# First feed-forward phase: input and products transposed by DMA, half a rounding moved to ScalarE, row y ahead of the input chain, tiles unrolled

**Trace summary.** One profiled execution on the slowest core, in us unless ns is written; L12 is line 12 of the kernel. 1 busy time (PEld: TensorE's weight loads), 2 busy tenths in 40 slices (PEclk: granted clock), 3 DMA queues, 4 the chain that ended last, 5 costly groups with the idle time before them and its releaser, 6 DMA issues.

```text
span 1751.5 us, 29464 instructions
## 1 busy us (share of the span) xinstructions
PE 1670.3 (95%) x9988; PEld 1352.9 (77%) x9988; DVE 1283.5 (73%) x2805; ACT 1043.4 (60%) x2094; POOL 835.9 (48%) x870
## 2 busy tenths in 40 slices
PE   7999999899888999999999999999999999889997
PEld 6999999655456888988889888888888888744443
DVE  4333666488677687797878878778787777789996
ACT  4654555366566566675656656656576565556665
POOL 1111111255466546365453644635546354358886
PEclk9999999899998999999999999999999999899999
DMA  8754666522443211214212123131223311232121
GB/s 291 280 233 188 239 248 259 212 90 96 141 135 137 85 61 53 92 49 152 66 61 84 49 86 133 49 97 48 74 71 121 97 48 64 87 132 73 55 73 43
DMA packets 94082, 203.67 MB, mean 116 GB/s; under 512 B 8336, under 2 KB 42128, under 8 KB 89616
## 3 DMA queue, kind: packets, MB, share of 16 engines
q1 hardware_dynamic: 93968, 202.22, 33.0%
HBM read 157.23 MB, written 44.96 MB: 115 GB/s over the span
## 4 chain that ended last, share of the span: by engine, by line
PE 52%; DVE 7%; POOL 6%; issue 3%; ACT 1%; DVEq 0%; POOLq 0%
PE c_A L65 17%; PE c_D L65 8%; PE c_C L65 5%; PE c_B L65 5%; PE c_B L1468 3%; POOL d_h L1067 2%; PE c_C L1468 2%; PE c_C L1459 2%; PE c_D L1459 2%; PE d_ps L882 2%; PE c_A L1459 2%; PE c_B L1459 1%; DVE d_up L1136 1%; POOL d_x_res L1074 1%; DVE d_gate L1133 1%
## 5 line engine op out<-in xcount | busy, mean ns | idle before, releaser
L1635 ACT ACTIVATE c_probs<-c_probs,c_n_bias,c_q_scale 128x384 f32<-128x384 f32 (+1 forms) x256 | 192.5, 754 | 173.8 <-DVE c_n_bias L1903 172.0
L1774 POOL TENSOR_TENSOR c_k_sse<-c_k_ss,c_consts 128x2 f32<-128x2 f32 x64 | 12.5, 195 | 444.1 <-DVE c_k_ss L1858 444.0
L1914 DVE TENSOR_SCALAR c_probs<-c_probs,c_p_inv 128x384 f32<-128x384 f32 (+1 forms) x256 | 104.7, 452 | 4.6
L65 PE MATMUL c_D<-c_wq_hi,c_xnT_hi 128*128 128x512 f32 x256 | 105.8, 413 | 0.0
L65 PE MATMUL c_D<-c_wq_hi,c_xnT_lo 128*128 128x512 f32 x256 | 100.5, 392 | 0.0
L65 PE MATMUL c_D<-c_wq_lo,c_xnT_hi 128*128 128x512 f32 x256 | 99.8, 390 | 0.0
L1854 DVE TENSOR_TENSOR c_oT_lo<-c_A,c_oT_hi 128x512 fp32r<-128x512 f32 x64 | 44.2, 691 | 73.6 <-ACT c_oT_hi L1649 73.4
L65 PE MATMUL c_A<-c_probsT_hi,c_v_hi 128*128 128x512 f32 x224 | 89.5, 399 | 0.0
L65 PE MATMUL c_A<-c_probsT_lo,c_v_hi 128*128 128x512 f32 x224 | 89.0, 397 | 0.0
L65 PE MATMUL c_A<-c_probsT_hi,c_v_lo 128*128 128x512 f32 x224 | 88.9, 397 | 0.0
L1762 POOL TENSOR_TENSOR c_q_rows<-c_q_a,c_q_b 128x512 f32<-128x512 f32 x64 | 82.9, 1295 | 6.9 <-POOL c_q_b L1758 3.8
(11 more groups left out here) (301 smaller groups left out, 5866.9 us busy)
## 6 DMA issues: line engine op xcount, KB each, us to landing
a_ffn_raw<-in_ffn_w SPq DMA_DIRECT2D x8, 3072.0 KB, 17.2
a_ffn_raw<-in_ffn_w SPq DMA_DIRECT2D x8, 2496.0 KB, 10.7
c_raw_xn<-xnT SPq DMA_DIRECT2D x64, 256.0 KB, 3.3
c_raw_ctx<-in_ctxT SPq DMA_DIRECT2D x32, 512.0 KB, 4.8
c_x_res<-xw SPq DMA_DIRECT2D x32, 512.0 KB, 3.7
xw<-c_y SPq DMA_DIRECT2D x32, 512.0 KB, 3.2
ffn_ternary<-a_ffn_out SPq DMA_DIRECT2D x4, 1536.0 KB, 15.2
ffn_ternary<-a_ffn_out SPq DMA_DIRECT2D x4, 1248.0 KB, 8.1
```

The source lines that it names most:

```text
L65: mm = pe.matmul(out, a, b, start=(k == 0), stop=(k == n - 1))
L1635: ins = act.activation(probs[:, u, j, 0:kb * P], probs[:, u, j, 0:kb * P], ACT.Exp, bias=n_bias[:, u, j:j + 1], scale=q_scale[:, u // 2, h ...
L1914: ins = dve.tensor_scalar(row, row, p_inv[:, u, j:j + 1], None, ALU.mult)
```

**Timings so far.**

| what | value |
|---|---|
| median of 3 runs | 1754.28 us (1751.76 to 1756.39) |
| profiled execution, its span | 1753.26 us, 1751.5 us |
| TensorE busy | 1670.3 us (95%) |
| VectorE busy | 1283.5 us (73%) |
| ScalarE busy | 1043.4 us (60%) |
| GpSimd busy | 835.9 us (48%) |
| transposes of hq on TensorE (L863) | 14.2 us, 208 instructions |
| rounding of hq on GpSimd (L1080) | 49.7 us, 32 instructions of 1573 ns |

**Computes.**

```python
x = x + _L0_ffn_ref(_layernorm(x, axis=-1), L0_ffn_w_gate, L0_ffn_w_up, L0_ffn_w_down)

def act_quant(x):
    scale = 127.0 / jnp.clip(jnp.max(jnp.abs(x), axis=-1, keepdims=True), EPS, None)
    return jnp.clip(jnp.round(x * scale), -128.0, 127.0) / scale
def bitlinear(x, w):
    return jnp.einsum('bsd,od->bso', act_quant(x), weight_quant(w))
gate = jax.nn.silu(bitlinear(x, w_gate))
up = bitlinear(x, w_up)
return bitlinear(gate * up, w_down)
```

**Modification.** In phase b alone (crossbar=True, biased=False there, so "skew" is off):

- xq and hq are transposed by DMA from SBUF to SBUF, issued by SyncE; xqT has two buffers, and hq goes in two parts, chunks 0 to 5 and 6 to 12. Only the input of tile 0 still goes by TensorE. The copies of these transposes out of PSUM are gone.
- Of hq, GpSimd rounds one half and ScalarE the other.
- On VectorE row y (sum with the residual, and its moments) comes ahead of the normalising and maximum of the input of n + 2, and the maximum of the first half of h behind the second gated product. xq_f shares the buffer of xn.
- Input n + 3 is loaded once input n + 2 has been normalised, behind the stores of the tile; the down product of row n - 1 waits for its transposes.
- Tiles 0 to 9 are all written out.

```diff
+    ffn = ffn_program(nc, d, t, width, biased, ternary, src, dst, w_scale, [area[i] for i in range(4)], crossbar=True)
...
-    x_ln, xn, xq_f = (t.sb(n, [P, D]) for n in ("x_ln", "xn", "xq_f"))
+    x_ln, xn = (t.sb(n, [P, D]) for n in ("x_ln", "xn"))
+    xq_f = xn if crossbar else t.sb("xq_f", [P, D])
     xq = t.sb("xq", [P, D], BF16)
-    xqT = t.sb("xqT", [P, KC, P], BF16)
+    xqTs = [t.sb(f"xqT{i}", [P, KC, P], BF16) for i in range(1 + crossbar)]
...
+        if crossbar:
+            for n in range(B_LOOP_END):
                 tile(n, n)
             return
...
+        def load_x(n):
+            sp.wait_ge(ln["xn"], n)
+            sp.dma_start(x_ln[:, :], x_t[n]).then_inc(loaded["x"], 16)
+
+        def turn_x(n):
+
+            sp.wait_ge(ln["xq"], n + 1)
+            if n > 1:
+                sp.wait_ge(full["up"], 2 * (n - 1))
+            sp.dma_start_transpose(xqT_of(n)[:, :, :], xq[:, :]).then_inc(turned["x"], 16)
+
+        def turn_hq(n):
+
+            if n > 0:
+                sp.wait_ge(full["y"], n)
+            sp.wait_ge(hs["hq"], n + 1)
+            sp.dma_start_transpose(hqT[:, 0:LO, :], hq[:, 0:LO * P]).then_inc(turned["lo"], 16)
+            sp.wait_ge(hs["hq1"], n + 1)
+            sp.dma_start_transpose(hqT[:, LO:HC, :], hq[:, LO * P:width]).then_inc(turned["hi"], 16)
+
+        def crossbar_tile(n, k):
+            front, mid, late, _, prep = parts(k)
+            if n == 0:
+                load_x(2)
+            if late:
+                sp.wait_ge(done["ynT"], n - 1)
+                sp.dma_start(d["xnT"][n - 2], ynT[:, :, :]).then_inc(storedT, 16)
+            row = n - 2 if skew else n - 1
+            if 0 <= row < NT:
+                sp.wait_ge(done["y"], row + 1)
+                sp.dma_start(out_t[row], y[:, :]).then_inc(stored, 16)
+            if n == 0 or row >= 0:
+                if row + 1 < NT:
+                    sp.dma_start(x_res[:, :], x_t[max(row + 1, 0)]).then_inc(loaded["res"], 16)
+            if skew and n == NT:
+                sp.wait_ge(done["y"], NT)
+                sp.dma_start(out_t[NT - 1], y[:, :]).then_inc(stored, 16)
+            if n == 0:
+                turn_x(1)
+            if n + 3 < NT:
+                load_x(n + 3)
+            if front and not (skew and n == NT - 1):
+                turn_hq(n)
+            if prep:
+                turn_x(n + 2)
...
+        def crossbar_front(n, k):
+            front, mid, late, _, _ = parts(k)
+            if front:
+                if n > 0:
+                    pe.wait_ge(turned["x"], 16 * n)
+                else:
+                    pe.wait_ge(done["xqT"], 1)
+                for half_no in range(2):
+                    for w, a, name in ((w_gate, 0, "gate"), (w_up, 1, "up")):
+                        if not biased and n == 0 and (half_no, a) != (1, 0):
+                            continue
+                        if n > 0:
+                            pe.wait_ge(done[name], 2 * n - 1 + half_no)
+                        if skew and n > 1 and (half_no, a) == (1, 1):
+                            pe.wait_ge(done["y"], n - 1)
+                        if not biased and n > 1 and (half_no, a) == (0, 1):
+                            pe.wait_ge(done["y"], n - 1)
+                        if not biased and n > 2 and (half_no, a) == (1, 0):
+                            pe.wait_ge(done["ynT"], n - 2)
+                        if half_no == 0 and n == 0:
+                            pe.wait_ge(loaded[name], 16)
+                        if a == 1 and n == 0 and up_free is not None:
+                            pe.wait_ge(up_free[0], up_free[1 + half_no])
+                        products(half_no, w, a, xqT_of(n)).then_inc(full[name], 1)
...
+            if late:
+                pe.wait_ge(lny["yn"], n - 1)
+                if front:
+                    pe.wait_ge(done["gate"], 2 * n + 2)
+                else:
+                    pe.wait_ge(done["ynT"], n - 2)
+                rows_T(n)
...
+        def crossbar_down(n, k):
+            front, mid, _, _, _ = parts(k)
+            if mid and not skew:
+                if front:
+                    pe.wait_ge(done["up"], 2 * n + 1)
+                else:
+                    pe.wait_ge(done["y"], n - 1)
+                last_product(n - 1)
...
+        def crossbar_tile(n, k, between):
+            front, mid, late, _, prep = parts(k)
+            if front:
+                if n > 0:
+                    act.wait_ge(hs["prod"] if biased else done["up"], 2 * n)
+                for half_no in range(2):
+                    if biased:
+                        act.wait_ge(done["gate"], 2 * n + half_no + 1)
+                        act.activation(hid(gate, half_no), hid(gate, half_no), ACT.Silu).then_inc(hs["silu"], 1)
+                    else:
+                        act.wait_ge(full["gate"], 2 * n + half_no + 1)
+                        act.wait_ge(ln["dq"], n + 1)
+                        act.activation(hid(gate, half_no), halves(area[2 * half_no]), ACT.Silu, scale=x_dq[:, 0:1]).then_inc(done["gate"], 1)
+                    if half_no == 0 and between is not None:
+                        between()
+            if late:
+                if n > 2:
+                    act.wait_ge(storedT, 16 * (n - 2))
+                act.wait_ge(full["ynT"], n - 1)
+                act.copy(flat(ynT), y_T).then_inc(done["ynT"], 1)
+            if skew and prep:
+                act.wait_ge(ln["nb"], n + 3)
+                act.wait_ge(ln["xq"], n + 2)
+                act.activation(xn[:, :], x_ln[:, :], ACT.Identity, bias=nbias[:, :], scale=rstd[:, :]).then_inc(ln["xn"], 1)
+            if front:
+                act.wait_ge(hs["inv"], n + 1)
+                for half_no in range(2):
+                    act.activation(hid(h, half_no), hid(h, half_no), ACT.Identity, bias=magic, scale=h_inv[:, :]).then_inc(hs["hq_f"], 1)
+                if not (skew and n == NT - 1):
+                    act.wait_ge(hs["hq_f"], 2 * n + 2)
+                    if n > 0:
+                        act.wait_ge(turned["hi"], 16 * n)
+                    act.activation(hid(hq, 1), hid(h, 1), ACT.Identity, bias=minus_magic).then_inc(hs["hq1"], 1)
+            if prep:
+                quantise_x(n + 2, 2)
...
-                for half_no in range(2):
+                for half_no in range(1 if crossbar else 2):
                     pool.wait_ge(hs["hq_f"], 2 * n + half_no + 1)
-                    if half_no == 0 and k > 0:
+                    if crossbar and k > 0:
+                        pool.wait_ge(turned["lo"], 16 * n)
+                        pool.wait_ge(turned["hi"], 16 * n)
+                    elif half_no == 0 and k > 0:
                         pool.wait_ge(full["hqT"], n)
                     pool.tensor_tensor(hid(hq, half_no), hid(h, half_no), magic.unsqueeze(2).broadcast_to([P, 2, Q4]),
                                        ALU.subtract).then_inc(hs["hq"], 1)
+            if crossbar and mid and not biased:
+                rstd_of(lny, y_moments, y_var, y_rstd, n)
             if prep:
                 round_x(n + 2, 2)
-            if mid and not biased:
...
+        def plain_tile(n):
+            front, mid, _, next_x, prep = parts(n)
+            if front:
+                gated(n, 0, n)
+            yn_of_last(n, n)
+            if front:
+                gated(n, 1, n)
+                h_max_of(n, 0)
+            if prep:
+                x_moments(n + 2)
+            if front:
+                h_max_of(n, 1)
+                h_chain(n)
+            if next_x:
+                dequant_x(n + 1)
+            if mid:
+                y_row(n - 1)
+            if front:
+                dequant_h(n, mid)
+            if mid:
+                y_moments_of(n - 1)
+            if prep:
+                x_scale(n + 2, 2)
```

More of the change, by code:

```diff
@@ L793, in run @@
             for n in range(NT + 1):
+                tile(n, n)
+            return
+        if crossbar:
+            for n in range(B_LOOP_END):
                 tile(n, n)
@@ L881, in products, with rows_T @@
                 for c in range(KC):
-                    mm = pe.matmul(area[2 * half_no + a][:, q * 512:q * 512 + Q4], xqT[:, c, :],
+                    mm = pe.matmul(area[2 * half_no + a][:, q * 512:q * 512 + Q4], xT[:, c, :],
                                    w[:, c, col:col + Q4], start=(c == 0), stop=(c == KC - 1))
             return mm
+        def rows_T(n):
+            for c in range(KC):
+                mm = pe.transpose(y_T[:, c * P:c * P + P], yn[:, c * P:c * P + P], ident[:, :])
+            mm.then_inc(full["ynT"], 1)
@@ new lines, in last_product @@
+        def last_product(row):
+            if row == 0:
+                pe.wait_ge(loaded["down"], 16)
+            if skew and row == NT - 1:
+                pe.wait_ge(done["hqT_lo"], 1)
+            else:
+                pe.wait_ge(turned["lo"], 16 * (row + 1))
+            for c in range(HC):
+                if c == LO:
```

(107 more changed lines are left out.)

69 lines of the change are left out of this document (50 added, 19 removed).

**Predicted.** TensorE set phase b's pace before; the order on VectorE and ScalarE was expected to take over. Longer tiles (+14 us), regained load waits (-9) and the phase's end (+1) gave +6: 1760 us, range 1742 to 1775.

**After the run.** The kernel now needs 0.64% more time.

The kernel takes 1766.26 us (median of 5 runs, 1764.82 to 1768.21); the kernel before took 1755.42 us on the same chip (5 runs, 1751.76 to 1757.45). The ratio is 1.0064, 95% interval 1.0051 to 1.0078: slower by 10.8 us. The profiled execution took 1766.32 us with a span of 1764.5 us, 13.0 us more than the span before.

A forecast was written before the change was run, and what follows sets the result against it.

The forecast's parts named there:

- The sum behind the 6 us: Whole kernel: 14 us for longer tiles, less 9 of load waits, plus 1 at the phase's end: +6 us.
- The tile of phase b: Steady tiles, first feed-forward: Silu queued behind quantising idles VectorE; about 11.8 us a tile, 1.2 more, +14 over twelve tiles.
- VectorE's other 0.6 us: Steady tile of phase b: short gaps on VectorE, estimated at 0.6 us beside 9.2 us of its own work.
- The load waits: Phase b: x loaded earlier within its tile should win back most of the 9.1 us VectorE waited for it.
- The transposes by DMA: Phase b: some 4 to 5 us to land before TensorE wants them; price unknown, taken as hidden.
- The 1 us that the sum adds at the phase's end: End of phase b: 1 us more, added for the DMA transposes, otherwise taken as hidden.
- The rival, a faster kernel at 1736 us by a freed Silu: Phase b: Silu not held up, tile 9.8 us, 12 x 0.8 and 9 us won; faster by over 0.3%: 0.24.
- The premise that TensorE set the pace before: Steady tiles of phase b before: TensorE, busy 21.88 of 23 us at full clock, paces a 10.6 us tile.

**Why the prediction held, and what it left out.**

The kernel was predicted to take 1760 us, 6 more than before, in a range of 1742 to 1775, and took 1766.26, 10.8 more. The direction and the range held. The sum behind the 6 us was that of phase b, the changed feed-forward part, alone, and it held there; the step that failed is one that the sum took without saying so: that the phases behind phase b would last as long as before. The second feed-forward part, phase d, whose code is untouched, took 218.6 us instead of 209.8, and that is two thirds of the loss. That the total still fell into the range is owed to the range's width of 33 us: nothing in the forecast pointed at phase d.

- **The tile of phase b: right, in mechanism and size.** Predicted: with row y (the sum with the residual) ahead of the chain that normalises the next input, ScalarE's queue holds the next Silu behind quantising that input, VectorE stands idle for 0.80 + 0.93 us and handovers, and a tile takes 11.8 us instead of 10.6. Measured: VectorE idles 1.78 us before its first gated product and a tile takes 11.83 us. That this is the cause was shown by moving the quantising behind the Silu and nothing else: the tile fell to 10.68 us, and phase c, the attention part that follows, started 13.7 us earlier. Not all of VectorE's other 0.6 us were short gaps as estimated: 0.84 us of every second tile is a wait for a down product at a lower clock.
- **The load waits: right, as far as the traces show.** Predicted: loading x earlier in the tile wins back most of 9.1 us. In the changed kernel no engine waits for that load between 439 and 508 us, where the waits stood, and with the Silu freed phase c starts 9.1 us ahead of the kernel before at a tile of 10.68 us. The earlier load alone was not run.
- **The transposes by DMA: taken as hidden, and in the steady tiles they are.** They land 2.5 and 3.4 us after their issue (medians); TensorE's weight loads waited 0.6 us in all for those of hq, and once, at the start of phase b, 3.1 us for one of xq.
- **The sum of phase b: +6 predicted, +4.6 measured** at the start of phase c, and 2.7 to 4.6 over all traces of kernels with one or the other phase b. 12 x (11.83 - 10.6) - 9.1 = 5.7 us by the measured tile. The 1 us that the sum adds at the phase's end was not measured by itself.
- **Phase d: not in the sum, and the main cause of the measured loss.** It lasted 218.6 us instead of 209.8 (+8.8 of the 13.0 us between the two spans), with the very same instructions. Writing out phase b's loop lengthened VectorE's list from 2386 to 2545 instructions, and two instructions 256 places apart in it, the normalising behind phase d's first row and the eleventh row's sum with the residual (y), started 0.2 and 0.4 us late. In the kernel before, VectorE starts that normalising 0.10 us ahead of GpSimd's rounding of 4.0 us. Late, it comes second. In the first row the normalising took 2.09 us instead of 0.54, and the next row came after 14.05 us instead of 12.32. In the eleventh, two instructions of 0.22 and 0.54 us took 1.78 and 2.20 us, TensorE idled 4.3 us and ran at half its clock behind it, and the next row came after 17.64 us. Shown in both directions: ten one-column writes put into VectorE's list of the changed kernel at the start of phase d took phase d from 218.6 to 211.5 us and the kernel from 10.8 to 4.4 us above the kernel before (1758.71 us); seventeen such writes in the kernel before, with no other change, took it from 1754.27 to 1764.19 us and phase d to 219.1. The time at which phase d starts is not the cause: delayed by 4.5 us in the kernel before, it left phase d at 209.8 us, and in three variants of the changed kernel with a list of the same length, which started phase d about 13 us earlier, the same two rows were long (14.05 to 15.32 us and 17.62 to 17.92 us).
- **The rival, a faster kernel at 1736 us by a freed Silu:** half of it came true once the Silu was freed. Phase b gave the 9.1 us, but not the shorter tile: 10.68 us. VectorE is then busy 21.84 of 23 us, its normalising taking 1.3 us instead of 0.54 beside GpSimd; but with VectorE's old order it is busy 19.71 of 23 us and the tile takes 10.69 us all the same. That kernel, with the Silu freed, took 1751.9 us because phase d was still 218.6 us long.
- **The premise that TensorE set the pace before: not borne out.** With the transposes off TensorE, VectorE's old order and GpSimd rounding both halves, TensorE is busy 20.25 instead of 21.88 of 23 us, and the tile takes 10.48 us against 10.6. In that trace TensorE's up product waits up to 1.09 us for VectorE's y, and VectorE then 0.70 us for the product; whether these waits set the 10.48 us was not tested.

Why GpSimd being first costs VectorE so much, the trace shows only as durations: 2.20 us instead of 0.54 while GpSimd's rounding runs. The Trainium skill's page "SBUF — State Buffer", section "Who interferes with whom", says that the two engines share a pair of ports, that a VectorE instruction in a two-port mode, which a tensor_scalar (the normalising is one) can enter, contends with GpSimd for it, and that whoever issues first holds it for the whole instruction while the other fully blocks. The traces agree as to who waits, with 0.10 us of lead in the good order and 2.20 us for 0.54 in the bad one. One instance does not fit by the starts that the profile shows: in the kernel with seventeen writes a normalising that started 0.04 us ahead of the rounding took 2.21 us too. That the ports are the reason was not tested.

On the late starts, the Trainium skill's page "Runtime: NRT & Kernel Launch", section "Instruction fetch mechanics", says that an engine's instructions are fetched in blocks of 256 and that the cost of crossing into the next is mostly hidden. The 256 agrees with the distance of the two late instructions in this list; hidden it was not, with 0.2 to 0.4 us at each, though at two such places ahead of a wait for GpSimd no lateness is to be seen. That the fetch itself is what is late was not shown; that the place in the list decides was.

What stays open: in the kernel with seventeen writes a second stall (3.2 us) followed from a y that was only 0.07 us late and stood at no such place, and I did not find why. Nor is it known why the late place lies ten instructions further down the list of the kernel before than the changed kernel's list made me expect. A margin of 0.10 us can be lost to more than one thing.

**What to carry to other kernels.**

When a change puts an engine's work in another order, follow each queue that it feeds: an instruction that now ends later holds up all that stands behind its consumer in that consumer's queue, here a Silu that needed nothing of it. A phase whose code is untouched may still change: where two engines start within 0.1 us of each other and one of them takes several times as long when it comes second, 0.2 us ahead of them can decide several microseconds, and unrolling a loop elsewhere is enough. Compare the length of every phase in the two traces before explaining a total by the phase that was changed, and look there for the longest instance of each instruction, not its median.

**What the runs showed of the hardware that was not expected.**

- In the changed kernel VectorE started 0.2 and 0.4 us late at two places of its list 256 instructions apart; ten small instructions ahead of them took the lateness away, and in the kernel before seven and seventeen put a late start of 0.3 to 0.4 us where there was none.
- A VectorE instruction on 128 x 2 values took 1.78 us instead of 0.22, and a normalising of 128 x 512 took 2.20 us instead of 0.54, when GpSimd's 128 x 1024 rounding had started ahead of them; in one row 0.07 us of delay was enough for the second, though it still started 0.04 us ahead of the rounding.
- After an idle time of 4.27 us TensorE was granted 0.50 of its clock, the 1.2 GHz level, over the next 5 us, and eight matmuls took 3.62 us instead of 1.89; in phase b, after 2.20 us of idling, 0.62 on the mean of the next 4.5 us, and after 1.15 us of idling 1.00.
- ScalarE rounds half of hq (128 x 832, f32 to bf16) in 0.99 us, where GpSimd takes 1.57 us.
